# Two top-2 expert stages of a fused graph and expert kernel: from all experts on all tokens to blocks of 512 sorted (slot, token) places

## The diff under test

Both touched stages lose `phase_route` and `phase_experts`, and get `phase_routed`, which has three parts. The other phases stay, but n5 and n8 also store their result, row by token, in a DRAM tensor `xn_rows` (2.6 MB), in 5 DMAs from SP.

First, the router (the same logits and top-2 steps) counts pairs for each expert, gives each pair a place so that the pairs of one expert fill whole blocks of 512 places, and turns this into two lists with one-hot matrices on TensorE: which token row each place takes (`get_i`), and to which row of a DRAM tensor `pair_y` its result goes (`put_i`). The number of blocks is fixed: `NBK` is (5000 + EX*511)//512, so 15 for e1 and 17 for e3, whatever the counts. `block_e` holds each block's expert.

Then `routed_blocks` runs these blocks, unrolled. For each block GpSimd gathers 4 x 128 rows of 1 KB (`fetch`), TensorE transposes them (`turn`, 8 transposes), ScalarE and VectorE split them, and SP fetches the block's weights, which ScalarE and VectorE split again for each block (`weights`; it was mostly GpSimd). The layers are as before. VectorE adds the expert's last bias, and GpSimd scatters 4 x 128 rows of the result (`put`). Each engine follows the order of `stages`. ScalarE and VectorE read the block's expert number into a register.

Last, `routed_sum` reads `pair_y` back (5 MB, 11 DMAs) and adds both results of each token, times their weights, to `m.x`, in 40 VectorE instructions. The token tiles `m.xn` and `m.o` are freed for the stage, through `without_tiles`.

```diff
+            if kept is not None:
+                for b in range(NB):
+                    if gamma is None:
+                        sp.wait_ge(ready, (b + 1) * TB)
+                    elif b < PC:
+                        sp.wait_ge(pool_ready, b + 1)
+                    else:
+                        sp.wait_ge(ready, (b + 1 - PC) * TB)
+                    sp.dma_start(kept[b * BLK:(b + 1) * BLK, :].rearrange("(t p) d -> p t d", p=P),
+                                 out[:, b * TB:(b + 1) * TB, :]).then_inc(stored, 16)
...
+def phase_routed(nc, m, name, kind, EX, wr, br, widths, mats, biases, bout, func, RB, held, wr1=None, br1=None):
...
+    r.FT = FT = [w // P for w in widths]
+    r.RT = RT = RB // P
+    r.NBK = NBK = (2 * N + EX * (RB - 1)) // RB
+    NPT = NBK * RT
+    MOSTB = -(-N // RB)
...
+    def load_weights(sp, b, i):
+        e = sp.value_load(r.block_e[0:1, b:b + 1], min_val=0, max_val=EX - 1)
+        sp.dma_start(r.w_stage[i][:, b % 2, :, :], mats[i][ds(e, 1), :, :].rearrange("a (k p) n -> p (a k) n", p=P)
+                     ).then_inc(r.w_in[i][b % 2], 16)
...
+                        sp.wait_ge(known, 1)
+                        for b in range(2):
+                            for i in r.own_layers:
+                                load_weights(sp, b, i)
...
+                        pe.matmul(psr[:, :, :], before[:, :], chosen[:, :, :], start=True, stop=False, skip_group_check=True)
+                        for t in range(NT):
+                            mm = pe.matmul(psr[:, t + 1:, :], ones16[:, :],
+                                           chosen[:, t:t + 1, :].to_broadcast([P, NT - t, EX]),
+                                           start=False, stop=(t == NT - 1), skip_group_check=True)
...
+                        for n in range(2 * NT):
+                            if n % NT == 0:
+                                pe.wait_ge(hot_low, n // NT + 1)
+                            mm = pe.matmul(pso[:, :, :], lows[:, n, :], highs[:, n, :, :],
+                                           start=(n == 0), stop=(n == 2 * NT - 1))
...
+                        top2_picks(own, dve, L, s, m.expert_no[:, :, 0:EX], NT, EX)
+                        dve.wait_ge(consts, 15)
+                        own.join(dve.tensor_tensor(hot[:, :, NT - 1, :], hot[:, :, NT - 1, :],
+                                                   valid[:, 0:1].unsqueeze(1).to_broadcast([P, 2, EX]), ALU.mult))
+                        dve.tensor_tensor(chosen[:, 0:NT, :], s.hot1, s.hot2, ALU.add).then_inc(counted, 1)
+                        top2_weights(own, dve, exp, s)
+                        dve.wait_ge(ranked, 1)
+                        own.join(dve.tensor_tensor(many[:, :, :], psr[:, NT, :].unsqueeze(2).to_broadcast([P, EX, MOSTB]),
...
+                        own.join(dve.tensor_tensor(hit[:, :, :], hi_no[:, :].unsqueeze(1).to_broadcast([P, 2 * NT, NPT]),
+                                                   flat_hi.unsqueeze(2).to_broadcast([P, 2 * NT, NPT]), ALU.is_equal))
+                        dve.sem_inc(hot_high, 1)
+                        dve.tensor_tensor(highs[:, :, 1, :], hit[:, :, :],
+                                          tile_no[:, :].unsqueeze(2).to_broadcast([P, 2 * NT, NPT]), ALU.mult)
+                        for u in range(2):
+                            cut = slice(u * NT, (u + 1) * NT)
+                            dve.tensor_tensor(lows[:, cut, :], lo_no[:, :].unsqueeze(1).to_broadcast([P, NT, P]),
+                                              flat_lo[:, cut].unsqueeze(2).to_broadcast([P, NT, P]),
...
+            routed_blocks(nc, m, name, r)
+        routed_sum(nc, m, name, pair_w, r.pair_y)
...
+def routed_blocks(nc, m, name, r):
...
+    def stages(weights, turn, layer, last):
+        for i in range(-NH - 1, NBK):
+            for j in r.own_layers:
+                if 0 <= i + 1 + NH - j < NBK:
+                    weights(j, i + 1 + NH - j)
+            if 0 <= i + NH + 1 < NBK:
+                turn(i + NH + 1)
+            for j in range(NH):
+                if 0 <= i + NH - j < NBK:
+                    layer(j, i + NH - j)
+            if i >= 0:
+                last(i)
...
+                def weights(i, b):
+                    if b + 2 < NBK:
+                        sp.wait_ge(w_low[i], b + 1)
+                        r.load_weights(sp, b + 2, i)
+                stages(weights, nothing, nothing, nothing)
+            @block.gpsimd
+            def _(pool):
+                def fetch(b):
+                    if b >= XB:
+                        pool.wait_ge(turned, b - XB + 1)
+                    for q in range(RT):
+                        pool.indirect_dma_start(x_rows[:, b % XB, q, :], None, m.xn_rows[:, :], bass.IndirectOffsetOnAxis(
+                            ap=r.get_i[:, b * RT + q:b * RT + q + 1], axis=0)).then_inc(x_in[b % XB], 16)
+                def put(b):
+                    for q in range(RT):
+                        pool.wait_ge(y_out, b * YG + q // YQ + 1)
+                        pool.indirect_dma_start(r.pair_y[:, :], bass.IndirectOffsetOnAxis(
+                            ap=r.put_i[:, b * RT + q:b * RT + q + 1], axis=0), y_rows[:, b % YB, q, :], None
+                            ).then_inc(y_put[b % YB], 16)
+                ahead = NH + 2
+                for b in range(-ahead, NBK):
+                    if 0 <= b + ahead < NBK:
+                        fetch(b + ahead)
+                    if b >= 0:
+                        put(b)
+                for u in range(YB):
+                    pool.wait_ge(y_put[u], 16 * RT * len(range(u, NBK, YB)))
+            @block.tensor
+            def _(pe):
...
+                def turn(b):
+                    pe.wait_ge(x_in[b % XB], 16 * RT * (b // XB + 1))
+                    if b >= TPB:
+                        pe.wait_ge(x_low, b - TPB + 1)
+                    for k in range(DK):
+                        for q in range(RT):
+                            mm = pe.transpose(tps[:, b % TPB, k, q * P:(q + 1) * P], x_rows[:, b % XB, q, k * P:(k + 1) * P],
+                                              m.ident[:, :])
+                    mm.then_inc(turned, 1)
...
+                def weights(i, b):
+                    act.wait_ge(r.w_in[i][b % 2], 16 * (b // 2 + 1))
+                    if b >= 2 and i == NH:
+                        act.wait_ge(y_mm, (b - 1) * YG)
+                    elif b >= 2:
+                        act.wait_ge(h_mm[i], (b - 1) * FT[i])
+                    act.activation(r.w_parts[i][0][:, b % 2, :, :], r.w_stage[i][:, b % 2, :, :], ACT.Copy).then_inc(w_high[i], 1)
+                def turn(b):
+                    act.wait_ge(turned, b + 1)
+                    if b >= 2:
+                        act.wait_ge(h_mm[0], (b - 1) * FT[0])
+                    act.activation(x_parts[0][:, b % 2, :, :], tps[:, b % TPB, :, :], ACT.Copy).then_inc(x_high, 1)
+                def layer(i, b):
+                    e = act.value_load(r.block_e[0:1, b:b + 1], min_val=0, max_val=EX - 1)
+                    if b:
+                        act.wait_ge(h_low[i], b)
+                    if b >= 2 and i == NH - 1:
+                        act.wait_ge(y_mm, (b - 1) * YG)
+                    elif b >= 2:
+                        act.wait_ge(h_mm[i + 1], (b - 1) * FT[i + 1])
+                    for f in range(FT[i]):
+                        bias = r.b_sb[i][:, ds(e, 1), f]
+                        act.wait_ge(h_mm[i], b * FT[i] + f + 1)
+                        act.activation(h_sb[i][:, f, :], h_ps[i][:, f, 0:RB], r.func, bias=bias)
+                        act.activation(h_parts[i][0][:, b % 2, f, :], h_ps[i][:, f, 0:RB], r.func, bias=bias).then_inc(h_act[i], 1)
...
+                def weights(i, b):
+                    dve.wait_ge(w_high[i], b + 1)
+                    dve.tensor_tensor(r.w_parts[i][1][:, b % 2, :, :], r.w_stage[i][:, b % 2, :, :],
+                                      r.w_parts[i][0][:, b % 2, :, :].bitcast(F32), ALU.subtract).then_inc(w_low[i], 1)
+                def turn(b):
+                    dve.wait_ge(x_high, b + 1)
+                    dve.tensor_tensor(x_parts[1][:, b % 2, :, :], tps[:, b % TPB, :, :], x_parts[0][:, b % 2, :, :].bitcast(F32),
+                                      ALU.subtract).then_inc(x_low, 1)
+                def layer(i, b):
+                    dve.wait_ge(h_act[i], (b + 1) * FT[i])
+                    dve.tensor_tensor(h_parts[i][1][:, b % 2, :, :], h_sb[i][:, :, :], h_parts[i][0][:, b % 2, :, :].bitcast(F32),
+                                      ALU.subtract).then_inc(h_low[i], 1)
+                def last(b):
+                    e = dve.value_load(r.block_e[0:1, b:b + 1], min_val=0, max_val=EX - 1)
+                    if b >= YB:
+                        dve.wait_ge(y_put[b % YB], 16 * RT * (b // YB))
+                    for g in range(YG):
+                        n = b * YG + g
+                        dve.wait_ge(y_mm, n + 1)
```

(45 more changed lines are left out.)

315 lines of the change are left out of this document (305 added, 10 removed).

## What the kernel has to compute

```python
# step 4 (e1): 6 experts, three matrices of 256x256, relu; router: two layers, softmax
expert_logits = softmax(relu(xn @ router_w1 + router_b1) @ router_w2 + router_b2)
top_w, top_i = top_k(expert_logits, 2)
routing_weights = softmax(top_w)
h1 = relu(einsum('bsd,edh->bseh', xn, expert_w1) + expert_b1)
h2 = relu(einsum('bseh,ehf->bsef', h1, expert_w2) + expert_b2)
expert_out = einsum('bsef,efo->bseo', h2, expert_w3) + expert_b3
x = x + sum over the two picked experts of expert_out * routing_weights
# step 6 (e3): 8 experts, W1 256x512, W2 512x256, exact gelu; router: xn @ Wr + br, top 2, softmax
for e in range(8):
    y = y + (gelu(xn @ W1[e] + b1[e]) @ W2[e] + b2[e]) * w_full[..., e]
x = x + y
```

## Baseline

| | |
|---|---|
| median of 3 runs | 3282.69 us (3279.51 to 3289.03) |
| the profiled execution | 3287.45 us, its span 3285.8 us |
| TensorE busy | 2588.3 us, 79% |
| VectorE, ScalarE, GpSimd busy | 1816.0, 1244.0, 349.2 us |
| mean granted clock of TensorE | 0.868 of full speed |
| largest group of VectorE | L1391, 364.4 us, 520 instructions |
| one kind of product in the output layer | L1258, 431.6 us, 1520 instructions, three kinds |

### Its profile

The page is one execution under the profiler, slowest core; times in us unless marked ns, Lnnn a source line. Parts: engine busy times, 40 slices in busy tenths (PEclk is TensorE's granted clock), DMA queues, the critical chain, the costliest instruction groups (busy, mean ns, idle before and its releaser), DMA issues. The chain is left out here.

```text
span 3285.8 us, 48863 instructions
## 1 busy us (share of the span) xinstructions
PE 2588.3 (79%) x14858; PEld 2004.3 (61%) x14859; DVE 1816.0 (55%) x4516; ACT 1244.0 (38%) x2290; POOL 349.2 (11%) x643
## 2 busy tenths in 40 slices
PE   5877884955929369996893899999478888569998
PEld 1333443534914148883493699999377777558887
DVE  8988884143470645553246444444567778635554
ACT  0235773013410026651241445444233332226665
POOL 2323330002020200001001001010100000000000
PEclk6888886976959769997896799999689999859999
DMA  1123432300013000003100000000022222000000
GB/s 39 48 96 126 162 160 93 139 1 26 1 42 124 4 22 11 19 10 128 59 1 18 13 14 26 13 26 1 2 87 75 77 77 71 10 12 20 19 19 32
DMA packets 99376, 157.95 MB, mean 48 GB/s; under 512 B 20259, under 2 KB 76777, under 8 KB 99231
## 3 DMA queue, kind: packets, MB, share of 16 engines
q1 hardware_dynamic: 98131, 153.28, 13.7%
q0 software_dynamic: 1104, 2.76, 0.3%
HBM read 100.65 MB, written 55.37 MB: 47 GB/s over the span
## 5 line engine op out<-in xcount | busy, mean ns | idle before, releaser
L1391 DVE TENSOR_TENSOR e_h_low<-x_feat,e_h_high 128x512 fp32r<-128x512 f32 (+1 forms) x520 | 364.4, 703 | 520.7 <-ACT e_h_high L1316 520.7
L1315 ACT ACTIVATE x_feat<-e_hps,e_b 128x512 f32<-128x512 f32 (+1 forms) x520 | 368.1, 708 | 516.5 <-issue 291.2
L1258 PE MATMUL e_yps<-e_w_high,e_h_high 128*128 128x256 f32 x1520 | 431.6, 284 | 4.2 <-DVE e_h_low L1391 4.1
L1258 PE MATMUL e_yps<-e_w_high,e_h_low 128*128 128x256 f32 x1520 | 430.5, 283 | 0.0
L1258 PE MATMUL e_yps<-e_w_low,e_h_high 128*128 128x256 f32 x1520 | 430.4, 283 | 0.0
L1316 ACT ACTIVATE e_h_high<-e_hps,e_b 128x512 fp32r<-128x512 f32 (+1 forms) x520 | 364.7, 701 | 0.0
L1230 PE MATMUL e_hps<-e_x_high,e_w_high 128*128 128x512 f32 (+1 forms) x760 | 298.7, 393 | 78.7 <-POOL e_w_low L1184 55.6
L1670 DVE SCALAR_TENSOR_TENSOR att_masked<-dinv_row,att_thr,x_feat 128x512 fp32r<-128x512 f32 x400 | 278.1, 747 | 109.4 <-PE att_ps L1782 94.3
L318 PE MATMUL count_ps<-hot_key,hot_lo 128*128 128x320 f16 x960 | 282.7, 355 | 50.5 <-DVE hot_key L300 27.1
L1782 PE MATMUL att_ps<-att_xl_parts,att_masked 128*128 128x260 f32 x1600 | 265.8, 311 | 60.2 <-DVE att_masked L1670 57.3
L1230 PE MATMUL e_hps<-e_x_low,e_w_high 128*128 128x512 f32 (+1 forms) x760 | 297.6, 392 | 0.0
(11 more groups left out here) (343 smaller groups left out, 3663.1 us busy)
## 6 DMA issues: line engine op xcount, KB each, us to landing
g_at<-counts_t_high SPq DMA_DIRECT2D x12, 2560.0 KB
x_feat<-counts_high SPq DMA_DIRECT2D x40, 640.0 KB, 4.3
counts_t_high<-turn_high SPq DMA_DIRECT2D x20, 640.0 KB, 3.0
counts_t_low<-turn_low SPq DMA_DIRECT2D x20, 640.0 KB, 4.2
counts_high<-row_high SPq DMA_DIRECT2D x20, 640.0 KB, 3.0
counts_low<-row_low SPq DMA_DIRECT2D x20, 640.0 KB, 4.1
xn_tok<-in_L_ffn_W SPq DMA_DIRECT2D x16, 512.0 KB, 4.6
g_at<-counts_t_high SPq DMA_DIRECT2D x15, 512.0 KB, 7.5
```

What stands on the lines that cost most here:

```text
L1258: mm = pe.matmul(y_ps[0:tokens, q, 0:D], h_parts[-1][h][:, v % 2, k, q * P:q * P + tokens], w_parts[-1][w][:, u, k, :], start=(k == 0 and ...
L1315: act.activation(h_sb[i][:, f, 0:w], h_ps[i][:, f, 0:w], func, bias=bias, scale=scale)
L1391: dve.tensor_tensor(h_parts[i][1][:, v % 2, f, 0:w], h_sb[i][:, f, 0:w], h_parts[i][0][:, v % 2, f, 0:w].bitcast(F32), ALU.subtract).then_ ...
```

## On the chip

The edit saved 6.1% of the run time.

The changed kernel took 3084.47 us (median of 4 runs, 3075.53 to 3085.86), the kernel before 3281.57 us (median of 4, 3279.51 to 3289.03). The ratio is 0.939, with a 95% interval of 0.9366 to 0.9413: 197 us less, where the forecast of 3046 asked for 236. The profiled execution took 3075.53 us, its span is 3073.9.

The account below looks back on a forecast made before the run. Both stages were taken as TensorE-bound, the new loop as paced by GpSimd's queue. 51 (e1) + 192.5 (e3) - 2 (routing) - 4.5 (stores) = 237 us off 3287.45: 3050 profiled, median 3046 us; own range 3020 to 3075, whole range 2992 to 3120.

Parts of the forecast that it names:

- the rivals of the clock: TensorE's clock falls in each wait for rows, adding 0.9 us a period, 22 us in all: 3068 us; chance 25%.
- longer serial parts: Routing +16 us, `routed_sum` +12 us each, port loss at its upper bound +30 us: 3114 us; chance 9%.
- TensorE's own work: TensorE's work for one new block: 9.45 us in e1 and 12.3 us in e3.
- The queue's order: GpSimd's next gathers stand behind scatters awaiting an earlier block's output; with port loss and landing, periods 12.7 (e1), 13.5 us (e3).
- The length of a pass: In e1, from a block's transposes to the end of the second bias addition: 10.6 us.
- Port loss and landing: GpSimd issues stretched beside VectorE's SBUF subtractions, 2.3 (e1) or 2.5 us (e3) a block; rows land after 1.7 + 1.5 us.
- e1's sum: Stage e1: start 21.7 us, eleven periods 139.7, tail and `routed_sum` 22; total 215.5 us against 266.7, 51 less.
- e3's sum: Stage e3: block 2 at 16.7 us, 14 periods 189.0, then the ends; total 263 us against 455.4, 192.5 less.
- Routing and stores: Both routers together +2 us (-6 to +16); the row stores of n5 and n8 together +4.5 us (0 to 9).
- TensorE-paced: GpSimd's issues hide and nothing collides; periods 10.8 (e1) and 12.3 us (e3), 38 us less: 3008 us; chance 17%.
- issues of 2.8 us or more turn the sign: GpSimd scatters cost far more than gathers; 2.8 us an issue cancels the gain, 3.0 us gives 3317 us; chance 3%.
- It doesn't do what it says: Block counts undone by data, or waits running e1's engines one after another, a 27 us period, no gain; chance 1%.

Follow-up runs that it names:

- the run with the plain write: Changed kernel with each block's four scatters replaced by one plain SP DMA writing 512 rows in order (results not permuted): 2997.62 us, ratio 0.9124.
- third buffer: Changed kernel with three instead of two buffers for gathered rows, each block fetched one iteration earlier, in both stages: 3057.65 us, ratio 0.9309.
- eight gathers: Changed kernel with each block's results written by one plain DMA and each gather done twice, the second into an unread tile: 3074.62 us, ratio 0.9363.
- The runs with fillers: Changed kernel with six useless TensorE matmuls in e1 before the row wait of every second block from block 5: 3085.94 us, ratio 0.9397.
- The probes: Kernel with only e3 on sorted pairs, plus unused GpSimd DMAs in old e1's first blocks: 16 gathers 3111.31 us, 16 plain 3103.93, 24 gathers 3123.28.
- the run with plain DMAs: Kernel with only e3 on sorted pairs, plus 16 unused plain GpSimd DMAs in a row, then four groups of four, in old e1: 3103.93 us.
- the two kernels with four indirect DMAs a block: Changed kernel with one plain SP DMA in place of each block's four scatters, 2997.62 us, or of its four gathers, 2996.19 us.
- the run with 24 gathers: Kernel with only e3 on sorted pairs, plus 24 unused gathers in a row, then two groups of four, in old e1: 3123.28 us.

## Looking back

### Why the prediction was right, and where its sum was off

The forecast was right in direction, in what bounds the stages, and in its whole range (2992 to 3120). The measured 3084.47 lies above the 3020 to 3075 that it gave itself, between the rivals of the clock (3068) and of longer serial parts (3114). By its steps:

**TensorE's own work.** 9.45 and 12.3 us a block forecast, 9.24 and 12.09 shown by the run with the plain write. Right.

**The queue's order.** The loop (output, scatters, gathers, landing) is there: GpSimd's wait ended by the bias addition, TensorE's by the gather. Taking it out of e3 (third buffer) brought 13.8 down to 12.5 us; taking out scatters or gathers brought both stages to TensorE's pace. With eight indirect DMAs and no loop, by either way (third buffer; eight gathers), e1's period is 11.9 or 11.8 us, so there the loop is worth 1.5 us of 13.4 and the eight issues with their stands the 2.6 down to 9.24. Shown. Not forecast in this form: the waits come in every second period, and the block between runs freely.

**The length of a pass.** This is the term that failed. 10.6 us from the transposes to the second bias addition are right for an unhindered pass (10.38). In the five iterations of e1 that begin with a wait it was 15.12, 13.59, 12.53, 14.81 and 12.97, mean 13.8: 3.2 us more in every two periods. The prediction had the clock as a rival for this. The runs with fillers show passes of 16 us and more at full clock, so the clock isn't needed for it; its share in the other passes stays open. The probes showed what can do it: rows of indirect DMAs without a pause, which in this kernel are mostly 8 or 16 long. That it is they in each of these passes is argued from the unexplained stands, not shown pass by pass.

**Port loss and landing.** The port loss was too dear, and covered part of the miss. 2.3 us for e1 and 2.5 for e3 in a block were forecast; all gathers and scatters together lost 128 x (1.107 - 0.95) + 128 x (1.034 - 0.97) = 28 us over 32 blocks, 0.9 in a block. The median issue took 0.953 us (gather) and 0.974 (scatter). The stretched ones, such as 1.54 us at 1289.15 beside VectorE's subtraction from 1288.60 to 1289.82, lie beside subtractions with both inputs in SBUF: 48 issues beside one kind of these alone (L1552 or L1562) took 1.16 us on average and up to 1.95, while 33 beside L1557 alone, one input of which is in PSUM, took at most 0.99. Plain DMAs from the same queue weren't stretched beside such a subtraction (0.55 us each, beside one that ends at 1227.64 and after it, in the run with plain DMAs). Landing was as forecast in e1, 2.3 to 4.3 us in the five waits, 3.2 on average, against 1.7 + 1.5; in e3 it was 1.8 to 3.1.

**e1's sum.** Block 3's transposes were forecast at 21.7 us and came at 30.4 (1214.4 to 1244.81): 8.7 us. GpSimd's 16 issues are done at 21.0 there, 1 us behind the forecast; in the same time ScalarE stands 3.16 and 3.70 us with no releaser. Without gathers in that place it was some 21, so the row of gathers holds up ScalarE and TensorE just while the loop fills. Eleven periods: 147.7 for 139.7, 8.0 us. The tail, with the landing of the last scatters before the sum starts (1426.7 to 1430.9), some 6 us. The sum itself took 21.7 us, forecast 22. Together 22.7 (238.2 for 215.5), less 4.3 that the router was better than forecast: e1 missed by 18.

**e3's sum.** Start 5.0 us late (21.7 for 16.7), 14 periods 193.2 for 189.0, the rest 3.8; stage and router together missed by 12.

**Routing and stores.** +2 and +4.5 us were forecast; the router of e1 went from 51.3 to 48.0, that of e3 stayed (48.4 and 48.5), and what lies outside both stages got 1.3 us shorter in all.

In the profiled executions the gain is 3287.45 - 3075.53 = 211.9 us: 237 less the misses of 18.8 and 12.1, plus 5.8 for the stores and the rest. The other 15 us up to the difference of the medians are no matter of the mechanism: the profiled execution of before is 5.9 us above its median, the one of after 8.9 below.

**The rivals.** TensorE-paced (3008) is what the two kernels with four indirect DMAs a block are, 2998 and 2996; with eight only e3 came near it (12.5 us with the third buffer for 12.09). The clock's rival named the right sign, but lifting the clock gained nothing. That issues of 2.8 us or more turn the sign has fallen: 1.11 and 1.03 us on average, the slowest of 256 took 2.98. "It doesn't do what it says" has fallen with the counts of blocks and matmuls.

### What to carry to other kernels

When a new engine enters a loop, don't only add up its time: look at what its queue puts in front of the next block's inputs, and give the loads one buffer more than the double buffering of the compute. Price an indirect DMA by its issue and also by how many stand in a row: here four with a pause of 3 us were free for the others, sixteen in a row were not. Take it from the loop in question, though: in e3's loop 64 in a row cost TensorE some 0.4 us a block (12.5 us for 12.09). A stage's start, when all prefetches are issued at once, is such a row; it deserves its own line in the sum.

### What the runs showed of the hardware

Indirect DMAs in an unbroken row can hold up ScalarE and TensorE. In e1's old loop, beside 16 (22 us) TensorE lost 6.1 us, beside 24 (32 us) 17.0 us, ScalarE stood up to 16.47 us, and TensorE went on by one matmul every 1.4 us, within one accumulation and with no wait between. ScalarE was first late some 12 us into the row of 16 and 16 us into that of 24, and stood up to 3.6 us beyond the last. Plain DMAs from the same queue with the same bytes did nothing of the kind. Length alone doesn't decide: in e3 with the third buffer 64 in a row, one every 1.53 us where e1's rows have one every 1.25 to 1.47, left ScalarE one stand over 1 us. Whether the rate makes the difference or something else in e3's loop, no run separates. What is held up isn't shown either. Instruction supply would fit a TensorE that stops within a chain; "Runtime: NRT & Kernel Launch" of the Trainium skill, Instruction fetch mechanics, says that each engine streams its code by a DMA queue of its own and that this is mostly hidden. The traces have two queues of instruction packets, and in the run with 24 gathers neither has a packet between 1222 and 1267 us, before, in or at the end of ScalarE's stand (1244.55 to 1261.02). That speaks against a late packet, unless ScalarE's code comes by a queue that isn't traced. No run here separates instruction supply from another shared path.

A register load from SBUF took 0.28 us on ScalarE's queue in these stages (median of 30 in e1), where 0.55 was taken from the one row of before.
